# Expert weights loaded in the last four batches instead of one piece per batch, and a table cleared later, in an attention and mixture-of-experts kernel

## The chip, the cores and the metric

One core of one Trainium2 chip runs the whole program. The metric is device time in microseconds (us), the median of repeated executions. The engines are PE (TensorE, matmul), DVE (VectorE), ACT (ScalarE), POOL (GpSimd) and SP (SyncE, which here does nothing but issue DMAs). All DMAs share 16 DMA engines. Three issuers feed them: SP (queue q1 in the profile), POOL (q0) and ACT (q10).

## The reference

Sixteen batches of 128 rows by 512 features. First a cross attention whose queries and keys are laid out feature first (8 heads of 16 features, so that the 512 positions attend to each other), then a layer norm and a mixture of 8 experts in which each of the 2048 rows goes through the one expert that its router picks.

```python
x = x + tanh(g_xattn[0]) * xattn(layernorm(x), ctx, ctx)
#   per head: qk = einsum('bdm,bdn->bmn', q, k) / sqrt(16); sm = softmax(qk)
#             ret = einsum('bmn,bcn->bcm', sm, v)
x = x + tanh(g_ffn[0]) * ffn(layernorm(x), wg, W, b)
#   probs = softmax(xt @ wg); idx = argmax(probs); gate = probs[idx]
#   out[n] = gate[n] * (W[idx[n]] @ xt[n] + b[idx[n]])
```

The expert weights `W` are 8 x 512 x 512 float32, 8 MB in all.

## The kernel before

**Two stages.** The attention runs batch by batch, 0 to 15. After it the rows are grouped by expert into 23 slots of 128 rows, and each slot is gathered, multiplied with its expert's weights (`expert`, L1439) and scattered to the output. The first slot's work begins while batch 15 ends.

**A batch in the attention.** PE runs eight steps k. In a step it computes scores for the exponentials of this batch (`scores`, L1355), scores of the next batch for its maxima (`scores_for_max`, L1336, read by DVE in L947), and the product with the values (`values`, L1378, eight matmuls a step). ACT takes the exponentials (L848) and casts of the inputs of the batch three ahead (`cast_high`, L797, and others). Queries and keys are split into three bfloat16 parts, which POOL stores to DRAM in one 768 KB DMA a batch (`parts_dram`, L573) and SP loads back as stacks (L362, L369). The negated maxima ("shift") enter the query stack as three extra rows; half g = 0 of them is loaded by SP (L414), half g = 1 by POOL (`load_shift`, L627). Step k = 4 of a batch is the first that needs half g = 1. ACT's cast for batch 3 waits until the parts of batch 2 have landed in DRAM, since it writes into the same buffer.

**The softmax sums** go through DRAM: ACT takes them out (L830, L838), DVE inverts them (L978), SP stores them (`store_recips`, L395) and spreads them over the partitions (`spread_recips`, L406), POOL multiplies (L585, L597, L601), and DVE takes the statistics of the sum for the second layer norm (`stats2`, L1000). In batches 14 and 15 the inversion stays on the chip.

**What sets the order.** Every engine has its own program, written out by hand, and takes its instructions in order; semaphores tie them. `rounds` emits batches 0 and 1, a loop over batches 2 to 7, and batches 8 to 15 written out. On SP a wait holds back every DMA that stands behind it.

**What the change touches.** All of it is on SP. The weights arrive in 16 pieces of 512 KB (`load_weight`, L420): piece 0 at the start, and in each later batch one piece, which stands between the store of the inverted sums and their spread. PE waits for all 16 once, after the last attention product:

```python
            pe.wait_ge(w_loaded, 16 * NB)
            turn_slot(1, turned_bank(1))
```

`clear_table` (L426, 1024 KB) fills the table of slots with an "empty" mark; the first scatter into that table comes in batch 9. In batch 14 SP also loads the experts' biases (L493, four DMAs of 512 KB). The three DMAs of the shift on POOL come in `load_shift`, first thing after the maxima are split:

```python
                for t in range(NP):
                    pool.dma_start(q_stack[KS + t:KS + t + 1, B.p, g].rearrange("o j (c m) -> o (j c) m", c=NC),
                                 shift_parts[:, g, t]).then_inc(shift_in[g], 16)
```

Of the kernel before, what the change touches and what calls it, by code (L numbers as in the profile page):

```python
# [22 lines left out]
NB, ROWS, DM = 16, 128, 512  # L23
# [18 lines left out]
WIDE = 16  # L42
# [75 lines left out]
def wait(eng, sem, value):  # L118

    if not isinstance(value, int) or value > 0:  # L120
        eng.wait_ge(sem, value)


def stand_alone(eng):


    eng.nop(nofuse=True)
# [7 lines left out]
def by_transfer(B):  # L135

    return not isinstance(B.b, int) or B.b < TURNED


def build(nc, x_rows, x_perm, k_perm, v_t, w_t, wg_t, bias, g_attn, g_ffn, out):  # L140
    ctx = ExitStack()
    with ctx:
        def sb(name, shape, dt=F32):
            return ctx.enter_context(nc.sbuf_tensor(name, shape, dt))

        def sem(name):
            return ctx.enter_context(nc.semaphore(name))
# [3 lines left out]
        table_dram = nc.dram_tensor("table_dram", [NE * CAP, WIDE], I32, kind="Internal").ap()  # L151
# [21 lines left out]
        none_i = sb("none_i", [128, 256], I32)  # L173
        wg_sb = sb("wg_sb", [128, NC, NE])
        w_sb = sb("w_sb", [128, NC, NE, DM])
# [81 lines left out]
        table_set = sem("table_set")  # L257
# [4 lines left out]
        w_loaded = sem("w_loaded")  # L262
# [5 lines left out]
        pool_const = sem("pool_const")  # L268
# [38 lines left out]
        POOL_CONSTS = 15  # L307
# [29 lines left out]
        def _(sp):  # L337
            def load_rows_keys(B):
                wait(sp, rest_ready, B.b * 2)
                if not isinstance(B.b, int):  # L340
                    stand_alone(sp)
                sp.dma_start(xp_in[:], x_perm[bass.ds(B.b, 1)].rearrange("o p m -> (o p) m")).then_inc(xk_in, 16)
                sp.dma_start(k_in[:], k_perm[bass.ds(B.b, 1)].rearrange("o p m -> (o p) m")).then_inc(xk_in, 16)

            def load_values(B):
                wait(sp, v_ready, B.b)
                if not isinstance(B.b, int):
                    stand_alone(sp)
                sp.dma_start(v_in[:].rearrange("p c g j d -> p (c g j d)"),
                             v_t[bass.ds(B.b, 1)].rearrange("o p m -> (o p) m")).then_inc(v_loaded, 16)  # L350

            def load_residual(B):
                wait(sp, low_added if not B.known(NB - 1) else x1_done, B.b)
                if not isinstance(B.b, int):
                    stand_alone(sp)
                sp.dma_start(x_in[:], x_rows[bass.ds(B.b, 1)].rearrange("o p m -> (o p) m")).then_inc(x_loaded, 16)
# [15 lines left out]
            def load_stack(B, g):  # L372

                wait(sp, parts_out, B.b * 16)
                if not isinstance(B.b, int):
                    stand_alone(sp)
                wait(sp, scores_ready, B.b * (2 * STEPS) + (STEPS * (g + 1) - 4 * STEPS))
                if not isinstance(B.b, int):
                    stand_alone(sp)
                load_query_stack(B, g)  # L380
                load_key_stack(B, g)
# [6 lines left out]
            def store_recips(B, g):  # L388

                wait(sp, recips_in[g], B.b * (16 * NJ))  # L390
                if not isinstance(B.b, int):
                    stand_alone(sp)
                sp.wait_ge(sums_inverted[g], B.b + 1)
                stand_alone(sp)
                sp.dma_start(recip_dram[g].rearrange("j (t c) -> (j t) c", c=DM // 32), sums[:, g]).then_inc(recips_out[g], 16)  # L395

            def spread_recips(B, g):

                wait(sp, (low_added, x1_done)[g], B.b)
                if not isinstance(B.b, int):  # L400
                    stand_alone(sp)
                sp.wait_ge(recips_out[g], B.b * 16 + 16)
                stand_alone(sp)
                for j in range(NJ):
                    at = 32 * j + g * DH
                    sp.dma_start(scale[at:at + DH, g], recip_dram[g, j].partition_broadcast(DH)).then_inc(recips_in[g], 16)  # L406
# [7 lines left out]
                    sp.dma_start(q_stack[KS + t:KS + t + 1, B.p, g].rearrange("o j (c m) -> o (j c) m", c=NC),  # L414
                                 shift_parts[:, g, t]).then_inc(shift_in[g], 16)

            def load_weight(B):

                n = NC * NE * DM // NB
                sp.dma_start(w_sb[:].rearrange("p c e n -> p (c e n)")[:, bass.ds(B.b * n, n)],  # L420
                             w_t[bass.ds(B.b, 1)].rearrange("o p n -> (o p) n")).then_inc(w_loaded, 16)

            def clear_table():

                sp.wait_ge(pool_const, POOL_CONSTS)
                sp.dma_start(table_dram.rearrange("(k h p) o -> k h (p o)", h=WIDE // 2, p=256 // WIDE),  # L426
                             none_i[:].unsqueeze(1).to_broadcast([128, WIDE // 2, 256])).then_inc(table_set, 16)

            def store_record(B):
                sp.wait_ge(xn2_ready, B.b + 1)  # L430
                stand_alone(sp)
                sp.dma_start(recs_dram[bass.ds(B.b * ROWS, ROWS)], rec[:, B.p]).then_inc(rec_out[B.p], 16)
# [24 lines left out]
            sp.wait_ge(pads_in, 16)  # L457
            load_shift(Batch(0, 0), 0)
            load_rows_keys(Batch(1, 1))
            clear_table()  # L460
            load_weight(Batch(0, 0))

            def emit(B, prev, prev2, nxt, prep):
                if prev and nxt:
                    load_stack(B.plus(1), 1)
                if prev and by_transfer(B.plus(-1)):
                    store_recips(B.plus(-1), 1)
                    load_weight(B)
                    spread_recips(B.plus(-1), 1)
                elif B.known(NB - 1):  # L470
                    load_weight(B)
                if prev and nxt:
                    load_values(B.plus(1))
                if prev2:
                    store_record(B.plus(-2))
                load_residual(B)
                if B.known(0):
                    sp.wait_ge(dve_const, DVE_CONSTS)
                if not isinstance(B.b, int) or B.b + 2 < NB:
                    load_stack(B.plus(2), 0)  # L480
                if not B.known(NB - 1):
                    load_shift(B.plus(1), 0)
                if not isinstance(B.b, int) or B.b + 4 < NB:
                    load_rows_keys(B.plus(4))
                if by_transfer(B):
                    store_recips(B, 0)
                    spread_recips(B, 0)
                if B.known(NB - 2):
                    for g in range(NG):
                        sp.wait_ge(scores_ready, B.b * (2 * STEPS) + STEPS * (g + 1))  # L490
                        for s in range(2):
                            at = (s * NG + g) * 2 * DM
                            sp.dma_start(biases[:, at:at + 2 * DM], bias[at:at + 2 * DM].partition_broadcast(128)  # L493
                                         ).then_inc(bias_in, 16)

            rounds(sp, emit)
            store_record(Batch(7, 0))
# [1071 lines left out]
```

## Time and profile before

| | us |
|---|---|
| median of 3 runs | 549.38 |
| lowest and highest | 549.28 and 552.78 |
| the profiled execution | 549.38 |
| its span in the profile | 547.5 |
| PE busy | 498.9 (91%) |
| DVE busy | 435.2 (79%) |
| ACT busy | 348.4 (64%) |
| POOL busy | 344.3 (63%) |

The span runs from the first to the last instruction that the profile shows; 1.9 us of the execution lie around it. The start takes until about 42 us, batch 0 until about 72, and then a batch takes between 24.3 and 26.2 us. Batch 15 begins at about 421 us and the slots fill the rest.

### The profile page before, as it was taken

The page shows a single profiled execution, that of the slowest core. Times are in us where ns is not written, and L with a number is a line of the kernel's source. Part 1 is how long each engine was busy: PE and PEld are TensorE (multiplying, and loading weights), DVE is VectorE, ACT ScalarE, POOL GpSimd, SP SyncE. Part 2 cuts the span into 40 slices and gives each one's busy share as a digit, 9 for nine tenths or more (in the row PEclk, how much of TensorE's full clock was granted, in tenths as well). Part 3 has the DMA queues.
Part 4 walks back from the last instruction along what each step waited for, and adds up shares of the span by engine and source line. Part 5 has one row for each costly group of instructions (what it writes and reads, how often), then busy time and mean ns, then how long its engine had stood idle before and what let it go on. Part 6 is the DMA issues. An engine that isn't in the chain of part 4 may idle for free.

```text
span 547.5 us, 10106 instructions
## 1 busy us (share of the span) xinstructions
PE 498.9 (91%) x2580; PEld 177.2 (32%) x2580; DVE 435.2 (79%) x851; ACT 348.4 (64%) x428; POOL 344.3 (63%) x531
## 2 busy tenths in 40 slices
PE   0387999999999999999999999998998989899993
PEld 0012223333323333333323233333333244345451
DVE  5897789898999989899989989899998857334341
ACT  3223878888887888888887878886867831111110
POOL 7535377667676777767667688885466546644541
PEclk9999899999999999999999999999999999999998
DMA  4787356676666757676667756655554635643310
GB/s 137 224 179 231 77 156 179 169 224 183 196 194 180 213 171 196 199 231 176 189 195 184 208 176 188 203 159 166 148 163 131 208 139 189 194 138 126 113 59 0
DMA packets 51760, 92.96 MB, mean 170 GB/s; under 512 B 22898, under 2 KB 24946, under 8 KB 51688
## 3 DMA queue, kind: packets, MB, share of 16 engines
q1 hardware_dynamic: 36624, 67.33, 43.3%
q0 software_dynamic: 10560, 24.93, 13.9%
q10 hardware_dynamic: 4536, 0.23, 0.6%
q8 instruction: 17, 0.28, 0.2%
q14 instruction: 23, 0.19, 0.1%
HBM read 68.96 MB, written 28.41 MB: 178 GB/s over the span
## 4 chain that ended last, share of the span: by engine, by line
PE 49%; DMA 14%; SPq 9%; DVE 8%; POOL 7%; issue 5%; ACT 3%; ACTq 1%; POOLq 0%; another core or an unknown queue 0%; DVEq 0%
PE ps_pv L1378 13%; PE ps_ring L1336 12%; PE ps_scores L1355 11%; PE ps_scores L1439 10%; DMA recip_dram<-sums 4%; SPq L369 3%; SPq L406 3%; DMA sums<-high_num 3%; DVE neg_max L947 2%; DMA parts_dram<-prep 2%; DMA scale<-recip_dram 2%; SPq L362 2%; ACT probs L848 2%; DVE neg_max L1192 2%; ACTq L838 1%
## 5 line engine op out<-in xcount | busy, mean ns | idle before, releaser
L947 DVE TENSOR_REDUCE neg_max<-ps_ring 128x1 f32<-128x512 f32 x480 | 306.8, 681 | 28.0 <-PE ps_ring L1336 27.1
L848 ACT ACTIVATE probs<-ps_scores 128x1024 f32<-128x1024 f32 x256 | 251.3, 1023 | 59.1 <-PE ps_scores L1355 52.6
L1336 PE MATMUL ps_ring<-stacks 96*128 96x512 bf16 x480 | 167.0, 384 | 4.0 <-DVE neg_max L947 3.8
L1355 PE MATMUL ps_scores<-stacks 128*128 128x512 bf16 x512 | 153.9, 383 | 4.8 <-ACT probs L848 3.7
L1378 PE MATMUL ps_pv<-probs,v_ones 128*32 128x512 f32 x992 | 132.2, 605 | 1.2 <-DVE scale L984 1.2
L1336 PEld LDWEIGHTS ps_ring<-stacks 96*128 96x128 bf16 x480 | 46.5, 97 | 155.7 <-DVE neg_max L947 111.2
L1439 PE MATMUL ps_scores<-w_sb,f_xt 128*128 x184 | 83.5, 595 | 1.9 <-issue 1.0
L1355 PEld LDWEIGHTS ps_scores<-stacks 128*128 128x128 bf16 x512 | 48.1, 100 | 56.5 <-ACT probs L848 16.7
L824 ACT COPY f_xt<-ps_scores 128x512 f32<-128x512 f32 x22 | 12.9, 587 | 71.1 <-PE ps_scores L1422 57.6
L1439 PEld LDWEIGHTS ps_scores<-w_sb,f_xt 128*128 128x128 f32 x184 | 33.1, 190 | 35.3 <-issue 35.3
L565 POOL TENSOR_TENSOR prep<-prep 128x512 f32<-128x512 f32 x30 | 34.6, 1158 | 14.8 <-ACT prep L797 14.8
L676 POOL DMA_INDIRECT recs<-recs_dram,token_cols x23 | 23.7, 1029 | 29.0 <-DVE y_outs L1160 14.3
L1454 PE MATMUL ps_scores<-stacks 96*128 96x512 bf16 x32 | 16.4, 621 | 25.6 <-DVE up_to L925 20.2
L610 POOL CAST shift_parts<-shift 16x128 bf16<-16x128 f32 x32 | 9.0, 282 | 44.9 <-DVE shift L954 44.8
L571 POOL TENSOR_TENSOR prep<-prep 128x512 bf16<-128x512 f32 x30 | 34.1, 1156 | 3.1 <-ACT prep L802 3.1
L1378 PEld LDWEIGHTS ps_pv<-probs,v_ones 128*32 128x32 f32 x992 | 19.6, 108 | 41.0 <-issue 34.3
L797 ACT CAST prep<-prep 128x512 bf16<-128x512 f32 x32 | 19.7, 617 | 18.5 <-DMA prep<-k_perm 13.5
L597 POOL TENSOR_TENSOR high_num<-high_num,scale 128x512 f32<-128x512 f32 x14 | 17.8, 1274 | 21.2 <-DMA scale<-recip_dram 21.1
L627 POOL DMA_DIRECT2D stacks<-shift_parts x48 | 24.7, 517 | 9.1 <-POOL shift_parts L618 9.1
L1160 DVE SCALAR_TENSOR_TENSOR prep<-ps_scores,gate_cols,recs 128x512 f32<-128x512 f32 x11 | 8.3, 751 | 23.6 <-PE ps_scores L1439 23.6
L1160 DVE SCALAR_TENSOR_TENSOR y_outs<-ps_scores,gate_cols,recs 128x512 f32<-128x512 f32 x12 | 9.0, 747 | 20.2 <-PE ps_scores L1439 20.1
L802 ACT CAST prep<-prep 128x512 bf16<-128x512 f32 x32 | 19.8, 618 | 4.2 <-DVE prep L1166 2.7
(144 smaller groups left out, 491.4 us busy)
## 6 DMA issues: line engine op xcount, KB each, us to landing
stacks<-parts_dram SPq DMA_DIRECT2D x224, 64.0 KB, 3.1
parts_dram<-prep POOLq DMA_DIRECT2D x15, 768.0 KB
w_sb<-w_t SPq DMA_DIRECT2D x16, 512.0 KB
recs_dram<-rec SPq DMA_DIRECT2D x16, 512.0 KB
stacks<-parts_dram SPq DMA_DIRECT2D x32, 192.0 KB, 3.2
prep<-x_perm SPq DMA_DIRECT2D x16, 256.0 KB, 2.8
prep<-k_perm SPq DMA_DIRECT2D x16, 256.0 KB, 2.9
v_in<-v_t SPq DMA_DIRECT2D x16, 256.0 KB, 2.9
```

The lines of the kernel that those rows point to most:

```text
L565: nc.gpsimd.tensor_tensor(resid[:, s], src[:], parts[:, s, 0], ALU.subtract).then_inc(rest_ready, 1)
L571: nc.gpsimd.tensor_tensor(parts[:, s, 2], resid[:, s], parts[:, s, 1], ALU.subtract).then_inc(low_ready, 1)
L627: pool.dma_start(q_stack[KS + t:KS + t + 1, B.p, g].rearrange("o j (c m) -> o (j c) m", c=NC), shift_parts[:, g, t]).then_inc(shift_in[g], 16)
L676: pool.indirect_dma_start(recs_in[r], None, recs_dram[0:stored], bass.IndirectOffsetOnAxis(ap=token_cols[:, phase, col:col + 1], axis=0), ...
L797: nc.scalar.copy(parts[:, s, 0], src[:]).then_inc(high_cast, 1)
L802: nc.scalar.copy(parts[:, s, 1], resid[:, s]).then_inc(mid_cast, 1)
L848: nc.scalar.activation(probs[:, k % 2, 2 * jp:2 * jp + 2], ps_scores[:, jp], ACT.Exp).then_inc(exp_done, 1)
L947: nc.vector.tensor_reduce(neg_max[:, g, j, c:c + 1], ps_ring[:, SLOT[tile]], AX.X, ALU.max, negate=True).then_inc(ring_free, 1)
L1336: nc.tensor.matmul(ps_ring[:, SLOT[tile]], q_stack[0:KS, into.p, g, j, c * 128:(c + 1) * 128], k_stack[0:KS, into.p, g, j], start=True, st ...
L1355: last = nc.tensor.matmul(ps_scores[:, jp, j % 2], k_stack[0:KA, B.p, g, j, c * 128:(c + 1) * 128], q_stack[0:KA, B.p, g, j], start=True, ...
L1378: last = nc.tensor.matmul(into[32 * j:32 * j + 32], v_ones[:, B.p, c, g, j], probs[:, k % 2, j], start=c == 0, stop=c == NC - 1)
L1439: last = nc.tensor.matmul(bank, f_xt[:, s % 2, c], w_sb[:, c, bass.ds(e, 1)].rearrange("p o n -> p (o n)"), start=c == 0, stop=c == NC - 1)
```

## The change

The 16 weight pieces are no longer spread over the batches. Batches 0 to 11 load none. In batch 12 SP loads pieces 0 and 1, in batch 13 pieces 2 and 3 and, at its end, 4 and 5, in batch 14 pieces 6 to 9, and in batch 15 pieces 10 to 15. The clearing of the table moves from the start to the end of batch 1. No other engine's program changes.

```diff
-            def load_weight(B):
+            def load_weights(first, pieces):
 
                 n = NC * NE * DM // NB
-                sp.dma_start(w_sb[:].rearrange("p c e n -> p (c e n)")[:, bass.ds(B.b * n, n)],
-                             w_t[bass.ds(B.b, 1)].rearrange("o p n -> (o p) n")).then_inc(w_loaded, 16)
-
-            def clear_table():
-
-                sp.wait_ge(pool_const, POOL_CONSTS)
-                sp.dma_start(table_dram.rearrange("(k h p) o -> k h (p o)", h=WIDE // 2, p=256 // WIDE),
-                             none_i[:].unsqueeze(1).to_broadcast([128, WIDE // 2, 256])).then_inc(table_set, 16)
+                for piece in range(first, first + pieces):
+                    sp.dma_start(w_sb[:].rearrange("p c e n -> p (c e n)")[:, piece * n:(piece + 1) * n], w_t[piece]
+                                 ).then_inc(w_loaded, 16)
...
             load_rows_keys(Batch(1, 1))
-            clear_table()
-            load_weight(Batch(0, 0))
 
             def emit(B, prev, prev2, nxt, prep):
...
                     store_recips(B.plus(-1), 1)
-                    load_weight(B)
                     spread_recips(B.plus(-1), 1)
-                elif B.known(NB - 1):
-                    load_weight(B)
                 if prev and nxt:
                     load_values(B.plus(1))
+                if B.known(NB - 4):
+                    load_weights(0, 2)
+                if B.known(NB - 3):
+                    load_weights(2, 2)
+                if B.known(NB - 2):
+                    load_weights(6, 4)
+                if B.known(NB - 1):
+                    load_weights(10, 6)
                 if prev2:
                     store_record(B.plus(-2))
...
+                if B.known(NB - 3):
+                    load_weights(4, 2)
                 if B.known(NB - 2):
...
+                if B.known(1):
+                    sp.wait_ge(pool_const, POOL_CONSTS)
+                    sp.dma_start(table_dram.rearrange("(k h p) o -> k h (p o)", h=WIDE // 2, p=256 // WIDE),
+                                 none_i[:].unsqueeze(1).to_broadcast([128, WIDE // 2, 256])).then_inc(table_set, 16)
```

Three places on SP, as its DMAs stand in a row. Line numbers of the changed kernel are a few lower behind L430 (L420 is L421 there, L432 is L427). The first place is the end of the start, before:

```order
L414 DMA stacks<-shift_parts 1x16x128 x3
L342 DMA prep<-x_perm 128x512
L343 DMA prep<-k_perm 128x512
L426 DMA table_dram<-none_i 1024x1x256
L420 DMA w_sb<-w_t 128x1024
L356 DMA x_in<-x_rows 128x512
L369 DMA stacks<-parts_dram 16x2048 x6
```

and now:

```order
L414 DMA stacks<-shift_parts 1x16x128 x3
L342 DMA prep<-x_perm 128x512
L343 DMA prep<-k_perm 128x512
L356 DMA x_in<-x_rows 128x512
L369 DMA stacks<-parts_dram 16x2048 x6
```

The 1024 KB of the table and the 512 KB of piece 0 no longer stand ahead of batch 0's `x_in`. The second place is the end of batch 1 (the branch is the loop's), now:

```order
L414 DMA stacks<-shift_parts 1x16x128 x3
L342 DMA prep<-x_perm 128x512
L343 DMA prep<-k_perm 128x512
L395 DMA recip_dram<-sums 128x16
L406 DMA scale<-recip_dram 16x512 x4
L497 DMA table_dram<-none_i 1024x1x256
L322 UNCONDITIONAL_BRANCH
```

The clearing follows the spread of batch 1's low half there, where nothing stood. The third place is batches 14 and 15, before:

```order
L395 DMA recip_dram<-sums 128x16
L420 DMA w_sb<-w_t 128x1024
L406 DMA scale<-recip_dram 16x512 x4
L349 DMA v_in<-v_t 128x512
L432 DMA recs_dram<-rec 128x1024
L356 DMA x_in<-x_rows 128x512
L414 DMA stacks<-shift_parts 1x16x128 x3
L493 DMA stacks<-bias 128x1024 x4
L420 DMA w_sb<-w_t 128x1024
L432 DMA recs_dram<-rec 128x1024
L356 DMA x_in<-x_rows 128x512
```

and now:

```order
L395 DMA recip_dram<-sums 128x16
L406 DMA scale<-recip_dram 16x512 x4
L349 DMA v_in<-v_t 128x512
L421 DMA w_sb<-w_t 128x1024 x4
L427 DMA recs_dram<-rec 128x1024
L356 DMA x_in<-x_rows 128x512
L414 DMA stacks<-shift_parts 1x16x128 x3
L493 DMA stacks<-bias 128x1024 x4
L421 DMA w_sb<-w_t 128x1024 x6
L427 DMA recs_dram<-rec 128x1024
L356 DMA x_in<-x_rows 128x512
```

Batch 14 issues four pieces where one stood, and batch 15 six where one stood, straight behind the four of the biases.

## Rows read from the trace of the kernel before

**Rows 1.** Windows: stretch, its us, busy per engine, PE clock, DMA share, GB/s.
```profile
246.10:270.60 24.50, 24.50 (x143) 8.37 (x143) 22.32 (x42) 20.70 (x25) 17.53 (x28) 1.00 0.66 192
```

**Rows 2.** Chain that ended last, at the start: start us, us, what.
```profile
42.81 10.54 DMA parts_dram<-prep
```

**Rows 3.** Timeline of ACT in batch 0, the cast for batch 3.
```profile
53.43 0.62 ACT L797 CAST prep<-prep 128x512 bf16<-128x512 f32 x1 [4.90 <-DMA parts_dram<-prep]
```

**Rows 4.** Timeline of PE in batch 0, the value products of steps 0 to 2.
```profile
47.71 1.06 PE L1378 MATMUL ps_pv<-probs,v_ones 128*32 128x512 f32 x8
...
50.69 1.07 PE L1378 MATMUL ps_pv<-probs,v_ones 128*32 128x512 f32 x8
...
58.13 1.13 PE L1378 MATMUL ps_pv<-probs,v_ones 128*32 128x512 f32 x8
```

**Rows 5.** Timeline of SP at the end of the start.
```profile
41.18 0.62 SPq L426 DMA_DIRECT2D table_dram<-none_i  x1
41.84 0.66 SPq L420 DMA_DIRECT2D w_sb<-w_t  x1
42.55 1.03 SPq L356 DMA_DIRECT2D x_in<-x_rows  x1
```

**Rows 6.** Windows around that store; columns as in group 1.
```profile
42.00:44.00 2.00, 1.81 (x5) 0.54 (x5) 1.60 (x3) 0.50 (x1) 1.43 (x2) 1.00 1.01 349
44.00:46.00 2.00, 1.54 (x7) 0.54 (x6) 1.57 (x3) 1.55 (x2) 0.00 (x0) 1.00 1.02 307
...
54.00:56.00 2.00, 0.97 (x3) 0.34 (x4) 0.00 (x0) 2.00 (x4) 1.15 (x1) 0.73 0.00 0
56.00:58.00 2.00, 2.00 (x6) 0.49 (x4) 0.88 (x2) 2.00 (x3) 0.00 (x0) 0.50 0.00 0
```

**Rows 7.** Timeline: the previous 768 KB store, and the SP load that waited for it.
```profile
21.43 1.10 POOL L573 DMA_DIRECT2D parts_dram<-prep  x1 [0.31 <-POOL prep L571]
...
26.86 3.09 SPq L369 DMA_DIRECT2D stacks<-parts_dram  x6
```

**Rows 8.** Timeline of batches 2 and 9: sums taken, inverted, and DVE's waits for POOL.
```profile
99.18 1.17 ACTq L838 DMA_DIRECT2D sums<-high_num  x2
...
103.61 0.24 DVE L978 RECIPROCAL sums<-sums 128x16 f32<-128x16 f32 x1
...
114.07 0.69 DVE L1000 BATCH_NORM_STATS2 st<-rec 128x6 f32<-128x512 f32 x1 [0.34 <-POOL rec L601]
...
287.32 0.69 DVE L1000 BATCH_NORM_STATS2 st<-rec 128x6 f32<-128x512 f32 x1 [0.98 <-POOL rec L601]
```

**Rows 9.** Timeline of SP at the end of batch 14 and in batch 15.
```profile
417.78 2.00 SPq L493 DMA_DIRECT2D stacks<-bias  x4
419.82 0.75 SPq L420 DMA_DIRECT2D w_sb<-w_t  x1
420.67 0.89 SPq L432 DMA_DIRECT2D recs_dram<-rec  x1
```

**Rows 10.** Timeline of POOL in batch 15: the three DMAs of the shift.
```profile
424.64 1.65 POOL L627 DMA_DIRECT2D stacks<-shift_parts  x3 [0.57 <-POOL shift_parts L618]
```

**Rows 11.** Us to landing of POOL's shift: batch 15's three, and the page's median of 48.
```profile
DMA to landing us min/median/max: 4.2/4.3/4.7
...
stacks<-shift_parts POOLq DMA_DIRECT2D x48, 4.0 KB, 2.5
```

**Rows 12.** Chain that ended last, in batch 15.
```profile
425.79 4.70 DMA stacks<-shift_parts
...
430.53 1.04 PE ps_scores L1355 x4
...
439.44 2.30 another core or an unknown queue
```

**Rows 13.** Windows in batch 15; columns as in group 1.
```profile
421.00:423.00 2.00, 2.00 (x14) 0.53 (x13) 1.14 (x7) 2.00 (x3) 0.58 (x2) 1.00 0.94 199
...
425.00:427.00 2.00, 2.00 (x16) 0.47 (x13) 1.72 (x12) 1.29 (x2) 1.68 (x4) 1.00 1.00 399
427.00:429.00 2.00, 1.94 (x12) 0.23 (x4) 1.93 (x5) 1.97 (x3) 1.13 (x1) 1.00 0.80 296
429.00:431.00 2.00, 1.74 (x16) 0.56 (x16) 1.83 (x5) 1.50 (x3) 0.00 (x0) 1.00 0.18 58
```

**Rows 14.** Timeline of PE: the first expert product.
```profile
442.97 3.69 PE L1439 MATMUL ps_scores<-w_sb,f_xt 128*128 x8 [0.88 <-ACT f_xt L824]
```

## The prediction

> **What bounds the kernel now.** I read the page first: PE is busy 91% of the span, so in the attention a batch costs what PE needs. The windows by batch bear it out: batch 8 has 24.50 us of PE work in 24.50 us, while the DMA engines are 66% busy [rows 1]. DMA bandwidth is spare in the middle, so 16 weight pieces spread over 16 batches cost little there, and taking them away can give little. What matters is where a DMA ends the wait of an engine, so I went through the chain that ended last and the timelines for the two ends of the kernel. Two DMAs stand on it that the change can reach.
>
> The first is the store of batch 2's parts: issued at 42.81, 10.54 us long on the chain [rows 2], and ACT waits 4.90 us for it with a cast [rows 3]. PE feels it: its value products start at 47.71 and 50.69, 2.98 apart, and the next only at 58.13 [rows 4]. The second is batch 15's shift, issued by POOL in 424.64 to 426.29 [rows 10], of which the last DMA takes 4.70 us to land, and PE's scores of step 4 start at 430.53, right behind it [rows 12].
>
> Both are DMAs of POOL's queue, and both came while SP's queue had a backlog. Ahead of the store SP had issued the table's 1024 KB, 512 KB of weights and 256 KB of `x_in` [rows 5], and the engines were full at 349 and 307 GB/s [rows 6]. The store before it, of the same size, was issued at 21.43, and the load that waits for it went at 26.86, 5.4 us later [rows 7]. Ahead of the shift stood 2 MB of biases, a weight piece and a record [rows 9]; it landed after 4.2 to 4.7 us instead of the usual 2.5 [rows 11], just when the engines ran empty (399 GB/s, then 296, then 58 [rows 13]). **My reading: what POOL issues is served behind all that SP has issued before it.**
>
> **The change part by part**, against the profiled execution's own 549.38 us (547.5 of span and 1.9 around it), which is also the median of the runs.
>
> *The start.* Without table and weights the store has 1536 KB less ahead of it. At 307 to 349 GB/s these are 1.57 MB, 4.5 to 5.1 us, and 10.54 less that is 5.4 to 6.0, which agrees with the 5.4 of the store before [rows 7]. It lands at 48.2 to 48.9; ACT came free at 53.43 - 4.90 = 48.53 [rows 3], so the wait falls to 0.4 at most. What is late next is PE itself: at 2.98 a step, step 2's product comes at 53.67 instead of 58.13, a gain of 4.46 [rows 4]. The half clock that PE had behind its gap (0.73, then 0.50 [rows 6]) is inside that number. Bounds: 3.5 (another wait of ACT or POOL shows up) and 4.9. I take **-4.4**.
>
> *The middle.* The weight issue in SP's program is hidden while SP waits for the store of the sums, but the spread's DMAs are served behind its 512 KB, 1.3 us at 399 GB/s [rows 13]. POOL, and behind it DVE's statistics, get their input up to 1.3 us sooner. DVE waits there in three batches only, 0.34 us (two such) to 0.98 [rows 8], 1.7 in all. The rest is hidden under PE. Bounds 0 and -1.7; I take half, **-0.8**.
>
> *The table at the end of batch 1.* 1.05 MB at 307 to 349 GB/s occupy the engines for 3.0 to 3.4 us from about 99. ACT's small DMAs of the sums are issued from 99.18 on, and DVE inverts them at 103.61 without a wait [rows 8]; DVE's maxima queue behind that instruction, and PE behind the maxima. The last sums would be served behind the table and land some 1 us late. SP's own later DMAs move by 0.62 us, the issue of the table [rows 5], which the statistics' wait of 0.34 passes on. Bounds 0 (the last sums come after the table anyway) and 3.4. I take **+1.0**, the nearer to the lower end since the sums are taken over 2.5 us.
>
> *Batches 12 to 14.* Pieces 0 to 9 come behind the spread and the values, and drain (512 KB in 1.3 us, four in 5.3) before the next small DMA of POOL or ACT is issued. Only pieces 4 and 5 stand close ahead of the sums of batch 13. Bounds 0 and 1.3; I take **+0.2**.
>
> *Batch 15.* This is the part that costs. Six pieces are issued from 419.82 on, behind the biases. Issue takes 0.43 us on an idle queue and 0.75 to 0.89 there [rows 9], so all six are out by about 425, before POOL's shift is ready. Five more pieces than before are 2.62 MB, 6.6 us at 399 GB/s [rows 13]. The shift lands at 430.5 + 6.6 = 437.1, and PE's step 4 moves by as much: +6.6. PE has then stood still for 7 us; behind a gap of 3 us its clock showed 0.73 and 0.50 for some 3 us [rows 6], and at half clock PE's 2.1 us a step become more than ACT's 1.95. That is another 1.2 (bounds 0 and 2). Against it, ACT's 2.30 us before the first expert [rows 12] end in nothing that I can name, and a part may vanish: -0.3 (bounds 0 and -2.3). POOL's read of the slots waits in the same backlog, but its gathers move by less than PE does. The weights themselves are in time: the engines run empty at about 436, and PE asks for them before 442.97, which moves too [rows 14]. I take **+7.5**, bounds 5 and 9.
>
> Sum: 549.4 - 4.4 - 0.8 + 1.0 + 0.2 + 7.5 = **552.9 us**, 0.6% slower.
>
> **The rule that speaks against my reading.** If the DMA engines took turns between the queues, the shift's 4 KB DMAs would pass the weights: batch 15 would cost +0.5 (they share the engines for a moment), the table +0.3, and the sum would be 549.4 - 4.4 - 0.8 + 0.3 + 0.2 + 0.5 = 545.2. Against this stand the 10.54 us of a store that needed 5.4 [rows 2, 7] and the 4.2 to 4.7 us of a 4 KB DMA [rows 11]; for it, that ACT's sums of batch 1 land in time although SP is issuing loads then [rows 8]. The Trainium skill, page "DMA: Bandwidth & Descriptors", section "Queues, rings and completion order", says just this: each engine goes round robin between the queue rows that have work, a packet at a time. By that rule the trace should have shown the store starting amid the table, and it does not.
>
> **The rivals.**
> - *Turns between the queues*, 545.2 us, as above.
> - *SP cannot issue six pieces into a full queue.* The issues grew from 0.43 to 0.89 us [rows 9]. If they grow on to the time that a piece takes to drain, about 1.3 us or more, only some two extra pieces stand ahead of the shift: 1.05 MB, 2.6 us, with 0.8 for the clock. 549.4 - 4.4 - 0.8 + 1.0 + 0.2 + 3.4 = 548.8. The trace has no longer backlog than the biases, so it speaks for neither.
> - *The backlog drains slowly* (the slower side). In 421 to 423, with biases in flight, the engines moved only 199 GB/s though 94% busy [rows 13]. If the weights kept to 296, the stall would be 8.9 instead of 6.6, and at 199 it would be 13.2: 555.2 to 559.5. It decides against the kernel by over 1% below about 300 GB/s. Against it: 425 to 427 held weights and ran at 399.
>
> **How the numbers follow.** My forecast has 0.57, with a range of its own from 550.5 to 555.5. Turns between queues 0.15, a full queue 0.13, slow draining or a start that gives nothing back 0.12, the rest 0.03. The range that should hold 8 in 10 reaches from 545.5, which takes in a good part of the queues' turns and the full queue, to 556.0. About 1% is what a measurement of this kernel can tell from no change (543.9 to 554.9). Faster by more needs the start's gain and more than the middle has: 0.03. Slower by more: slow draining, and the upper end of my own case, 0.20. Within 1%: 0.77.
>
> **What would show each step right or wrong.** At the start: ACT's cast of batch 3 without a wait, PE's third value product near 53.7, and no clock below 1.00 there. In the middle: batches of 24.5 us, and DVE's statistics without waits. In batch 2: a wait of DVE's inversion for the sums. In batch 15: shift DMAs landing 10 us or more after their issue, a PE gap of 6 to 7 us ahead of step 4, a full DMA window until about 432 (everything is 4 us earlier there), and a PE clock below 1.00 after it. If the shift lands in 5 us, the main term is wrong, and the kernel is faster than before. If ACT waits for the store at the start as before, the first term is.

## The result, and the profile after

| | before | after |
|---|---|---|
| median of 17 runs each, us | 550.67 | 559.63 |
| lowest and highest, us | 546.97 and 554.19 | 553.67 and 564.23 |
| the profiled execution, us | 549.38 | 557.37 |
| its span, us | 547.5 | 555.6 |

The changed kernel is **slower by 1.5%**: the ratio of the times is 1.0153, with a 95% interval of 1.0127 to 1.0179. It leaves out the four executions of the changed kernel that were over 1.5% above its fastest one, which the medians include. The forecast was 552.9 us in a range of 545.5 to 556.0. The direction was right, the size was not, and the place was not either.

To see where the time went, I cut both traces at the instruction with which ACT takes out the high half of each batch's sums (`high_num`). The windows between these cuts are the batches. The first three rows are batches 2, 12 and 13 of the kernel before; the columns are those of [rows 1].

```profile
98.42:123.16 24.74, 24.57 (x143) 8.33 (x143) 22.48 (x42) 20.75 (x25) 17.58 (x28) 1.00 0.67 186
...
347.11:371.43 24.32, 24.32 (x143) 8.36 (x143) 22.36 (x42) 20.80 (x26) 20.59 (x32) 1.00 0.62 178
371.43:397.56 26.13, 24.68 (x143) 8.35 (x143) 24.00 (x46) 18.30 (x22) 11.53 (x21) 1.00 0.51 144
```

And after, the same three batches:

```profile
94.29:121.58 27.29, 24.68 (x140) 8.30 (x143) 22.35 (x42) 20.86 (x25) 17.56 (x28) 1.00 0.66 191
...
343.47:374.46 30.99, 26.97 (x140) 8.69 (x143) 22.49 (x42) 21.01 (x25) 21.74 (x35) 0.89 0.59 166
374.46:402.58 28.12, 24.99 (x140) 8.45 (x143) 23.86 (x45) 18.41 (x22) 10.35 (x18) 1.00 0.52 138
```

Batch 12, in which only two weight pieces are issued, went from 24.32 to 30.99 us. Its DMA share is lower than before, 0.59 against 0.62: a mean over a batch doesn't show this trouble. The whole difference of 8.1 us between the spans of these two executions, piece by piece:

| stretch | predicted | after minus before |
|---|---|---|
| start, to batch 1 | -4.4 | -4.2 |
| batches 1 and 2 (late table) | +1.0 | +2.6 |
| batches 3 to 11 | -0.8 | -2.1 |
| batches 12, 13, 14 | +0.2 | +6.7, +2.0, +0.6 |
| batch 15 to the first expert product | +7.5 | +2.9 |
| the slots | 0 | -0.4 |

The last two rows come from the first expert product, at 442.97 before [rows 14] and 451.52 after, which is 19.7 and 22.6 us behind the begin of batch 15 (423.25 and 428.89).

**The start** went as forecast. These are the same instructions as in [rows 3, 4]: ACT's cast stands without a wait, and PE's third value product comes at 53.99.

```profile
49.17 0.62 ACT L801 CAST prep<-prep 128x512 bf16<-128x512 f32 x1
...
53.99 1.06 PE L1382 MATMUL ps_pv<-probs,v_ones 128*32 128x512 f32 x8
```

And the stretch in which PE's clock had shown 0.73 and 0.50 [rows 6] now shows 1.00:

```profile
54.00:56.00 2.00, 2.00 (x14) 0.65 (x14) 1.75 (x3) 1.61 (x4) 0.47 (x1) 1.00 0.39 105
56.00:58.00 2.00, 2.00 (x14) 0.44 (x11) 2.00 (x5) 1.79 (x2) 0.69 (x1) 1.00 0.15 45
```

**Batch 2** holds the wait that was forecast for the table's place, and it is longer: where DVE inverted the sums without a wait [rows 8], it waits.

```profile
103.08 0.25 DVE L982 RECIPROCAL sums<-sums 128x16 f32<-128x16 f32 x1 [3.33 <-DMA sums<-high_num]
```

**Batch 12** holds the surprise. The timeline of SP, ACT, DVE and PE there:

```profile
354.09 0.91 SPq L421 DMA_DIRECT2D w_sb<-w_t  x2
355.09 0.38 SPq L427 DMA_DIRECT2D recs_dram<-rec  x1
355.51 0.43 SPq L356 DMA_DIRECT2D x_in<-x_rows  x1
356.04 4.11 SPq L369 DMA_DIRECT2D stacks<-parts_dram  x6
...
356.60 0.61 ACTq L834 DMA_DIRECT2D sums<-low_num  x1
...
361.59 1.78 SPq L414 DMA_DIRECT2D stacks<-shift_parts  x3
...
364.61 0.25 DVE L982 RECIPROCAL sums<-sums 128x16 f32<-128x16 f32 x1 [2.13 <-DMA sums<-low_num]
...
369.15 1.03 PE L1359 MATMUL ps_scores<-stacks 128*128 128x512 bf16 x2 [2.44 <-DMA stacks<-shift_parts]
```

ACT sends the low sums at 356.60, and DVE can go on at 364.61. SP sends its half of the next shift from 361.59 on, 12 KB in all; counted from the begin of the batch that is 1.3 us later than before (18.1 against 16.8), since the two issues of the weights stand ahead and the stacks' issues take longer. For these three DMAs, the view of their line gives the us to landing (min, median, max), before:

```profile
DMA to landing us min/median/max: 2.3/2.6/3.0
```

and after:

```profile
DMA to landing us min/median/max: 5.3/5.3/6.3
```

The windows of that stretch show the DMA engines full from 359 to 367, and PE falling to half clock (2.4 to 1.2 GHz, 0.50 of full speed) behind the gap and working at it until about 375:

```profile
357.00:359.00 2.00, 2.00 (x14) 0.49 (x13) 2.00 (x4) 1.99 (x3) 1.82 (x4) 1.00 0.35 123
359.00:361.00 2.00, 2.00 (x15) 0.61 (x13) 2.00 (x5) 1.61 (x2) 1.17 (x3) 1.00 1.00 405
361.00:363.00 2.00, 1.95 (x12) 0.70 (x8) 1.45 (x3) 1.61 (x3) 1.85 (x3) 1.00 1.14 310
363.00:365.00 2.00, 1.27 (x10) 0.16 (x8) 0.39 (x2) 1.86 (x3) 1.70 (x3) 1.00 1.03 163
365.00:367.00 2.00, 1.04 (x5) 0.51 (x5) 2.00 (x4) 0.25 (x1) 1.73 (x3) 1.00 0.94 273
367.00:369.00 2.00, 0.00 (x0) 0.00 (x0) 0.20 (x1) 0.34 (x1) 0.98 (x1) 0.73 0.67 221
369.00:371.00 2.00, 1.85 (x5) 0.73 (x6) 0.35 (x1) 0.78 (x1) 0.00 (x0) 0.50 0.04 15
```

Read the last columns together: at full share, from 359 on, they move 405, 310, 163 and 273 GB/s. What comes behind the weights is the record, `x_in` and the stacks. The stretch was nearly full without the weights, too. These are the windows before in which the record, `x_in` and the stacks of batch 12 went (the batch began 3.6 us later there):

```profile
361.00:363.00 2.00, 2.00 (x14) 0.56 (x13) 2.00 (x5) 1.62 (x3) 1.77 (x5) 1.00 0.95 282
363.00:365.00 2.00, 2.00 (x14) 0.46 (x12) 2.00 (x5) 1.99 (x3) 1.23 (x4) 1.00 0.89 205
```

So there was little room for 1 MB more just there. That isn't all of it: from 357 to 359 the engines were busy for 0.35 only, although both pieces, the record and `x_in` had been issued. The pieces landed 5.6 us after their issue (median), where 1 MB at 399 GB/s takes 2.6. The other two kernels with this block in batch 12 have such a lull too (a stretch of 1 us at 0.45 in each, "The weights alone" and "Ten pieces in batch 15" below), and batch 11 with a single piece in this place has none. Its cause stays open.

Batches 13 and 14 show the same in small, in the chain that ended last (start us, us, what):

```profile
389.47 7.75 DMA sums<-low_num
...
405.18 4.94 DMA sums<-high_num
...
422.16 4.22 DMA stacks<-shift_parts
```

**Batch 15**, the part that was to cost 7.5 us. Six pieces go out from 425.55 to 429.54, POOL issues the three DMAs of its shift from 430.32 on, and PE waits for them:

```profile
425.55 3.99 SPq L421 DMA_DIRECT2D w_sb<-w_t  x6
...
430.32 1.64 POOL L631 DMA_DIRECT2D stacks<-shift_parts  x3 [0.57 <-POOL shift_parts L622]
...
437.05 0.81 PE L1359 MATMUL ps_scores<-stacks 128*128 128x512 bf16 x3 [1.09 <-DMA stacks<-shift_parts]
```

PE's step 4 starts 6.73 us after POOL's first issue; before, 5.89 us (424.64 to 430.53, [rows 10, 12]). That is 0.8 us more, not 6.6. And yet the DMA engines stayed full for another 4 us, until about 441, with PE's clock at 1.00:

```profile
435.00:437.00 2.00, 0.96 (x12) 0.28 (x6) 1.55 (x3) 1.19 (x3) 0.14 (x1) 1.00 1.02 408
437.00:439.00 2.00, 1.95 (x12) 0.47 (x12) 0.00 (x0) 1.53 (x2) 0.89 (x3) 1.00 1.07 408
439.00:441.00 2.00, 1.93 (x13) 0.28 (x11) 1.26 (x8) 1.97 (x3) 0.00 (x0) 1.00 0.93 369
```

POOL's shift overtook what was left of the backlog. So did POOL's next DMA, the list of the slots' rows, though with more delay: it is on the chain with 6.81 us, where it landed after 3.6 us before. Through it the gather comes later, for which PE waits before it can start the first expert:

```profile
432.73 6.81 DMA slot_tokens<-table_dram,slot_block
```

```profile
450.53 0.63 PE L1426 MATMUL ps_scores<-identity,recs 128*128 128x128 f32 x4 [2.47 <-DMA recs<-recs_dram,token_cols]
```

### The profile page after: what moved, and what is told of

It is laid out like the page before. It is cut to its first block, busy times and chain, and to the rows that moved or that the text cites. A ratio compares the mean times of both kernels' runs of the same rounds, so it can differ in the third digit from the quotient of the medians.

```text
span 555.6 us, 10053 instructions
## 1 busy us (share of the span) xinstructions
PE 498.3 (90%) x2539; PEld 177.6 (32%) x2580; DVE 436.1 (78%) x851; ACT 349.5 (63%) x428; POOL 343.9 (62%) x531
## 4 chain that ended last, share of the span: by engine, by line
PE 62%; DVE 15%; DMA 10%; issue 4%; SPq 2%; ACT 2%; POOL 2%; ACTq 2%; POOLq 0%; DVEq 0%; another core or an unknown queue 0%
PE ps_pv L1382 17%; PE ps_ring L1340 17%; PE ps_scores L1359 14%; PE ps_scores L1443 10%; DVE neg_max L951 4%; DVE neg_max L1196 3%; DMA sums<-high_num 2%; DMA slot_tokens<-table_dram,slot_block 2%; DMA stacks<-shift_parts 2%; ACTq L842 2%; DMA sums<-low_num 1%; PE ps_scores L1426 1%; PE ps_ring L1345 1%; PE ps_ring L1402 1%; DMA recs<-recs_dram,token_cols 1%
## 5 line engine op out<-in xcount | busy, mean ns | idle before, releaser
L1359 PE MATMUL ps_scores<-stacks 128*128 128x512 bf16 x471 | 145.4, 384 | 8.3 <-DMA stacks<-shift_parts 3.5
L801 ACT CAST prep<-prep 128x512 bf16<-128x512 f32 x32 | 19.7, 616 | 13.6 <-DMA prep<-k_perm 13.5
```

Source lines behind the costliest of these rows:

```text
L801: nc.scalar.copy(parts[:, s, 0], src[:]).then_inc(high_cast, 1)
L1359: last = nc.tensor.matmul(ps_scores[:, jp, j % 2], k_stack[0:KA, B.p, g, j, c * 128:(c + 1) * 128], q_stack[0:KA, B.p, g, j], start=True, ...
```

## The experiments

The first four ask which part of the change costs what, the fifth what holds POOL's shift in batch 15, and the last two look for a better kernel. The first and the last diff stand against the kernel before, the others against the changed one. Every ratio is to the kernel before as it was timed beside them: its median was 549.58 us beside the first four and 552.50 beside the last three, so their times in us are not to be compared across. The stretches are cut as above. A single execution's batch varies by a microsecond or so from one execution to the next (batch 15 with the same six pieces took 19.2, 21.3, 21.1 and 23.0 us), so I lean on the waits that end in a named DMA, and on the timed ratios.

### The table alone

```diff
             load_rows_keys(Batch(1, 1))
-            clear_table()
             load_weight(Batch(0, 0))
...
                                          ).then_inc(bias_in, 16)
+                if B.known(1):
+                    clear_table()
```

> The kernel before, with one part of the change: the table is cleared at the end of batch 1; the weight pieces stay one per batch. Theory: the start gives back about 4.2 us (batch 1 begins at about 70 instead of 73.9) less the 1.3 us that weight piece 0 still keeps ahead of the store, so 3 to 4; batch 2 pays about 2.6 in a wait of the vector engine for the sums; 1 us or less in all, a ratio of 0.997 to 1.000, and batches 12 to 15 are as before. Rival: the loss at the end comes from the whole program being shifted against the DMA queues and not from the weights; then batches 12 to 14 grow here too, by several us, and the ratio is above 1.005.

Measured: 548.92 us (547.17 to 551.13), a ratio of 0.9985 to the kernel before, interval 0.9958 to 1.0012. The start gave 4.3 us, and batch 2 took 27.21 instead of 24.74: DVE waited there for the last sums.

```profile
102.22 0.25 DVE L979 RECIPROCAL sums<-sums 128x16 f32<-128x16 f32 x1 [2.81 <-DMA sums<-high_num]
```

Batches 12 to 15 took what they took before (24.40 the 12th). So the table's new place takes back more than half of what the start gives, and the loss of the changed kernel lies in the weights.

### The weights alone

```diff
             load_rows_keys(Batch(1, 1))
+            sp.wait_ge(pool_const, POOL_CONSTS)
+            sp.dma_start(table_dram.rearrange("(k h p) o -> k h (p o)", h=WIDE // 2, p=256 // WIDE),
+                         none_i[:].unsqueeze(1).to_broadcast([128, WIDE // 2, 256])).then_inc(table_set, 16)
...
-                if B.known(1):
-                    sp.wait_ge(pool_const, POOL_CONSTS)
-                    sp.dma_start(table_dram.rearrange("(k h p) o -> k h (p o)", h=WIDE // 2, p=256 // WIDE),
-                                 none_i[:].unsqueeze(1).to_broadcast([128, WIDE // 2, 256])).then_inc(table_set, 16)
```

> The other part alone: the weight pieces as in the changed kernel, the table cleared at the start as before. Theory: start up to 1.3 us faster (piece 0 is gone from it), middle about 2 us faster, batches 12 to 14 about 9 us slower, of them 6 to 7 in batch 12; sum +6, ratio about 1.010 to 1.014. Rival (shift of the whole program): batches 12 to 14 cost little here.

Measured: 556.36 us (four executions), ratio 1.0157 (1.0096 to 1.0218). The whole loss is here. Batch 12 took 27.77 us; DVE waited 0.92 us for the low sums, and PE for the same shift:

```profile
369.39 0.61 PE L1358 MATMUL ps_scores<-stacks 128*128 128x512 bf16 x2 [2.55 <-DMA stacks<-shift_parts]
```

The batches 3 to 11, which had lost their weights, were 1.4 us longer than before in this execution, while with the weights kept (the table alone) they were 0.8 shorter. So the -2.1 of these batches in the changed kernel isn't shown to come from the weights. The start again gave 4.2 us, though the table's 1 MB stood ahead of the store: without piece 0 alone, ACT waited 1.16 us instead of 4.90 [rows 3], and PE didn't feel it. With the table gone and piece 0 kept it was 1.09. Either removal alone is enough for the start. And DVE still waited for POOL in its statistics in three batches of this kernel (0.46, 0.70 and 0.55 us), though no weights come there.

### Batch 12 without its block

```diff
-                if B.known(NB - 4):
-                    load_weights(0, 2)
+                if B.known(NB - 6):
+                    load_weights(0, 1)
+                if B.known(NB - 5):
+                    load_weights(1, 1)
```

> The changed kernel, with pieces 0 and 1 loaded in batches 10 and 11 instead of both in batch 12. Theory (the two pieces of batch 12 stand ahead of the sums on the scalar engine's queue and of the shift on the sync engine's): batch 12 is back at 24.3 to 24.6 us instead of 31.0 and the kernel is 6 us faster than the changed one, ratio to before 1.001 to 1.006. Rival (the long batch 12 is a chance event of the profiled execution, or comes from the stack loads): batch 12 stays above 27 us or the time stays near the changed kernel's.

Measured: 554.40 us (four executions), ratio 1.0121 (1.0062 to 1.0181). The expected 1.001 to 1.006 was missed, though batch 12 came as expected. Batches 11 and 12:

```profile
320.33:347.10 26.77, 24.73 (x141) 8.28 (x143) 22.39 (x42) 20.80 (x26) 21.66 (x33) 1.00 0.68 190
347.10:371.42 24.32, 24.14 (x140) 8.37 (x143) 22.42 (x42) 20.70 (x26) 19.40 (x31) 1.00 0.54 153
```

Batch 12 is back at 24.32. But batch 11, with a single piece in the same place of its program, took 26.77 (25.0 before), and PE waited there too:

```profile
344.15 0.61 PE L1361 MATMUL ps_scores<-stacks 128*128 128x512 bf16 x2 [1.55 <-DMA stacks<-shift_parts]
```

One piece was there before as well. What differs in the program is that it stood ahead of the spread and the values then, and now stands behind them, close ahead of the record, the stacks and the shift. Half of the block costs part of the price; its place matters as well as its size.

### The same blocks behind the shift

```diff
                 if prev and nxt:
                     load_values(B.plus(1))
-                if B.known(NB - 4):
-                    load_weights(0, 2)
-                if B.known(NB - 3):
-                    load_weights(2, 2)
-                if B.known(NB - 2):
-                    load_weights(6, 4)
...
                     load_shift(B.plus(1), 0)
+                if B.known(NB - 4):
+                    load_weights(0, 2)
+                if B.known(NB - 3):
+                    load_weights(2, 2)
+                if B.known(NB - 2):
+                    load_weights(6, 4)
```

> The changed kernel, with the pieces of batches 12 (two), 13 (the first two) and 14 (four) issued behind that batch's load of the shift instead of ahead of record, residual, stacks and shift; same bytes in the same batches. Theory (place in the queue): the shift lands within 3 us, the vector engine's waits of about 2 us for the low sums go, batches 12 to 14 cost at most 2 us more than before instead of 9, ratio to before 0.998 to 1.004. Rival (bytes per batch, wherever they stand): the time stays within 2 us of the changed kernel.

Measured: 552.76 us, ratio 1.0053 (1.0027 to 1.0079), a little above the 0.998 to 1.004 that were expected and clearly below the changed kernel's 1.0153. This is the cleanest test of the place, since every byte stays in its batch. Batches 12 to 14:

```profile
345.78:370.11 24.33, 24.15 (x140) 8.37 (x143) 22.38 (x42) 20.80 (x25) 20.58 (x32) 1.00 0.64 173
370.11:395.38 25.27, 24.51 (x140) 8.37 (x143) 22.55 (x46) 18.30 (x22) 11.48 (x21) 1.00 0.60 185
395.38:423.30 27.92, 25.80 (x146) 8.39 (x148) 22.34 (x50) 18.16 (x21) 16.42 (x29) 0.94 0.55 165
```

The same 1 MB in batch 12, issued from 364.13 on instead of 354.09, costs nothing: the shift ahead of it lands after

```profile
DMA to landing us min/median/max: 2.7/2.9/3.1
```

and DVE inverts the low sums without a wait. The batch that stays long is 14, behind all four pieces of batch 13. Pieces 2 and 3, now behind the shift, stood directly ahead of the store of the inverted sums (L395, 8 KB). It landed after 3.85 us, where SP had gone on 1.5 us after its issue before, and held back on SP what stands behind it: the spread, pieces 4 and 5, which I had left at the end of batch 13, and the stacks. These came late for PE:

```profile
407.51 0.39 PE L1340 MATMUL ps_ring<-stacks 96*128 96x512 bf16 x1 [1.93 <-DMA stacks<-parts_dram]
```

### Ten pieces in batch 15

```diff
-                if B.known(NB - 2):
-                    load_weights(6, 4)
                 if B.known(NB - 1):
-                    load_weights(10, 6)
+                    load_weights(6, 10)
```

> The changed kernel, with the four pieces of batch 14 moved into batch 15, so that ten pieces stand there behind the biases instead of six, 2.1 MB more. Theory now (what POOL issues is held up only by a bounded part of SP's backlog): the last DMA of POOL's shift of batch 15 lands 5 to 6 us after its issue and PE waits 1 to 2 us for it, as with six pieces. Rival, the reading on record (all that SP issued earlier goes first): the landing moves by a further 5.2 us, and PE waits 6 us or more.

Measured: 560.91 us in a single execution. Four more pieces, 2 MB, are issued in batch 15, eight or nine of the ten ahead of POOL's shift, and PE waits for it as long as with six pieces, 1.12 us against 1.09:

```profile
426.58 5.92 SPq L421 DMA_DIRECT2D w_sb<-w_t  x10
...
431.62 1.64 POOL L629 DMA_DIRECT2D stacks<-shift_parts  x3 [0.57 <-POOL shift_parts L620]
...
438.38 0.81 PE L1357 MATMUL ps_scores<-stacks 128*128 128x512 bf16 x3 [1.12 <-DMA stacks<-shift_parts]
```

From POOL's first issue to step 4 it is 6.76 us, with six pieces 6.73. The list of the slots' rows was read 6.96 us after its issue (434.03 to 440.99), with six pieces 6.84 (432.73 to 439.57). In the runs with six pieces the first number is 6.4 to 6.7, but for the kernel with the blocks behind the shift, 7.7 (PE waited 2.08 us there, and its clock fell to 0.52); the second is 6.7 to 6.9 in all of them. So here the delay doesn't grow with SP's backlog. With that fell the reading on which the forecast's largest term rested.

Batch 12, with its block as in the changed kernel, took 31.49 us in this run, so its price is no accident of one execution. But the waits share it otherwise: DVE waited 3.88 us for the low sums, and PE 0.85 us for a stack and only 0.36 us for the shift.

### All blocks placed by hand

Against the changed kernel, pieces 0 and 1 stand behind the shift of batch 12, 2 to 5 behind that of 13, 6 to 9 where they were, and 10 to 15 behind a wait for POOL's shift; the lines that are added:

```diff
+                if B.known(NB - 1):
+                    sp.wait_ge(shift_in[1], 48 * NB)
+                    load_weights(10, 6)
                 load_residual(B)
...
                     load_shift(B.plus(1), 0)
+                if B.known(NB - 4):
+                    load_weights(0, 2)
+                if B.known(NB - 3):
+                    load_weights(2, 4)
```

> The changed kernel with every block of pieces put where no small DMA follows it: pieces 0 and 1 behind the shift of batch 12, 2 to 5 behind the shift of batch 13, 6 to 9 as they were in batch 14, and 10 to 15 behind a wait for POOL's shift of batch 15. Theory (place decides): the batches from 12 on cost at most 2 us more than before, all of the start's gain of 4.2 us stays, the late table of batch 2 costs 2.5: 549 +- 1.5, ratio 0.996 to 1.001. Rival (the last weights now come too late, at 441 us or after, or the gathers share the engines with them): the time from batch 15 to the end grows by 2 us or more and the ratio is above 1.003.

Measured: 555.32 us, ratio 1.0054 (1.0015 to 1.0093), not the 0.996 to 1.001 of the theory; the rival came true. Batch 12 took 24.61 and batch 13 25.12, but the four pieces of 13 ran into the stacks of 14, and its own four into the next shift (PE waits of 2.44 and 1.80 us, the batch 30.57). At the end, which took 4.6 us more than before (128.8 against 124.2 from the begin of batch 15), the weights themselves came late:

```profile
447.57 0.65 PE L1425 MATMUL ps_scores<-identity,recs 128*128 128x128 f32 x4 [2.08 <-DMA w_sb<-w_t]
```

In none of the arrangements tried here did 8 MB in four batches come free.

### The table in a gap, the weights as before

```diff
             load_rows_keys(Batch(1, 1))
-            clear_table()
             load_weight(Batch(0, 0))
...
                     sp.wait_ge(dve_const, DVE_CONSTS)
+                    sp.wait_ge(parts_out, 32)
+                    clear_table()
```

> The kernel before with one edit: the table is cleared in batch 0, behind a wait for the landing of batch 2's parts, where the DMA engines are idle. Theory: the start's gain of 4.2 us comes without the 2.5 us in batch 2; weights one per batch as before: 545 us, ratio 0.990 to 0.994. Rival (the table delays the stacks of batch 2 or a shift there, as it did in batch 2): batch 0 or 1 is longer by 2 us and the ratio is 0.996 or more.

Measured: 548.12 us (545.02 to 552.09), against 552.50 for the kernel before, ratio 0.9939 (0.9896 to 0.9982). It is the only version that beats the kernel before, and it beats the changed one. The table goes out at 48.73, behind the store of batch 2's parts, past the DMAs that hold up the start; the start gave 4.3 us, and batch 2 keeps its length:

```profile
94.24:119.19 24.95, 24.50 (x140) 8.34 (x143) 22.54 (x42) 20.74 (x26) 17.56 (x28) 1.00 0.63 178
```

In the profiled execution (552.09 us, the slowest of its runs) batches 4 and 9 took 26.8 us each. In batch 4 PE waited 0.94 us for a stack and 0.62 for a shift; why these came late is open. The 0.6% rests on the timed runs; this profile adds nothing to it.

## Why the prediction was wrong

**The start, -4.4: right.** Measured -4.2, with ACT's wait and the half clock gone. One thing in it was not as told. The working made the store's delay proportional to the bytes ahead of it. With the table's 1 MB still there and only piece 0's 512 KB gone, worth 1.5 to 1.7 us at those rates, ACT's wait should have been some 3.3 us, and was 1.16. Since PE gained as much then, it has about 1 us of slack there. What did follow the bytes is the store's first packet. By the packets of POOL's queue (in stretches of 0.1 us) it moved 5.4 us after the store's issue in the kernel before, 3.9 without piece 0, 2.3 without the table and 1.5 without both.

**The table in batch 1, +1.0: the mechanism was right, the size was not.** Measured +2.6, inside the bounds of 0 and 3.4. I leaned to the lower end since the sums are taken over 2.5 us. DVE waited 3.3 us for the last of them, and only the last counts (2.8 with the table alone).

**The middle, -0.8: not shown.** DVE's waits in its statistics [rows 8] are gone in the changed kernel's execution, as forecast. But the kernel with the weights alone changed has three of them, 1.71 us in all, as much as the kernel before: it isn't these weights alone that make them. Batches 3 to 11 were 2.1 us shorter, but so far apart are single executions that this proves nothing: without weights there they stood at -2.1, +1.4, -0.7, -1.8 and -0.3 against the kernel before, with them (the two kernels that move the table alone) at -0.8 and +3.9.

**Batches 12 to 14, +0.2: this is the step that failed.** I wrote that the pieces "drain (512 KB in 1.3 us, four in 5.3) before the next small DMA of POOL or ACT is issued", with an upper bound of 1.3. Measured +9.3. Three things were wrong in it. I took the rate of an empty stretch, 399 GB/s, for one in which the record, `x_in` and the stacks follow on SP's own queue and hold the engines at 0.89 to 0.95 already. The pieces had not drained before ACT's sums were issued, 2.5 us behind them: they landed after 5.6 us, and the sums moved their first packet 4.6 us after their issue (1.7 before). And I looked for small DMAs of POOL and ACT alone, not for SP's own: the next batch's half shift (L414) stands in order behind everything, and landed after 5.3 to 6.3 us instead of 2.3 to 3.0. DVE's wait for the low sums (2.13) delays PE first, PE's wait for the shift (2.44) follows, and then comes the half clock. Which of the two weighs more changes from run to run: 0.92 and 2.55 with the weights alone, 3.88 and 0.36 with ten pieces in batch 15. With the block behind the shift both were gone, and batch 12 took 24.33 us: that shows it.

**Batch 15, +7.5: this failed too, in the other direction.** "What POOL issues is served behind all that SP has issued before it" is wrong. PE's step 4 came 0.8 us later behind the shift's issue with up to 2.62 MB more ahead of it, and no later in the run with ten pieces, of which eight or nine stood ahead. The rival "turns between the queues" had priced batch 15 at +0.5, near the 0.8 of this wait, though not the 2.9 of the whole stretch. The Trainium skill, page "DMA: Bandwidth & Descriptors", section "Queues, rings and completion order", says that an engine goes round robin between queue rows, a packet at a time. The trace agrees with this for the second half of the delay alone: from 434.1 on POOL's packets moved between SP's, with more of SP's to come. This rival's own time, 545.2, was further off than mine, since it held the same +0.2 for batches 12 to 14. The other 2.1 us up to the first expert product run through the list of the slots' rows, which took 6.8 us instead of 3.6 (the first gather started 8.3 us after the list's issue instead of 6.0), and which the prediction dismissed in half a sentence ("its gathers move by less than PE does"). In the other kernels with six pieces ahead of POOL's shift the stretch from batch 15 to the first expert product grew by 1.0 to 3.7 us.

Plain turns are not what the first half of the delay shows. For the store at the start, issued at 42.81 in the kernel before, the packets of the queues (packets, MB, share of the engines) from 43 to 48 are SP's alone:

```profile
q1 hardware_dynamic: 1177, 1.51, 105.4%
```

The same holds in the changed kernel's batch 15 from POOL's issue at 430.32 to 434, and then POOL's packets come, here until 437:

```profile
q1 hardware_dynamic: 423, 1.54, 102.7%
...
q0 software_dynamic: 96, 0.01, 2.7%
```

So the 10.54 us of the store [rows 2] were read rightly: SP's bytes went first. What was wrong is to take the same for a backlog of any size. The first packet of POOL's shift in batch 15 moved 3.2 to 4.1 us after its issue in the three kernels with one piece there, 3.8 to 4.4 with six, and 3.9 with ten. With none ahead, in the kernel placed by hand, it was 1.2. This fits a bounded part of SP's backlog that goes first, with turns behind it. No run tested what sets the bound.

**The sum.** Two errors of +9.1 and -4.6 stood against each other. The forecast's 552.9 was 6.7 below the median and 4.5 below the profiled execution, and the direction came right by luck, with the wrong batch as its reason. (1.3 of the 6.7 are the kernel before itself, whose median moved from 549.38 to 550.67.) The slowest rival, slow draining of batch 15 with 555.2 to 559.5, came near the time, but not by its mechanism: from 429 to 439 the engines ran at 399 to 420 GB/s.

## What to carry to other kernels

In this kernel a bulk load cost time where a small DMA that an engine soon waits for came behind it before it had drained, on its own queue or on another. It cost nothing where that DMA had slack: with the block behind the shift of batch 12 the store of the inverted sums came later too, and the batch took 24.33 us. Look at the DMA share in the 2 us slices around its place, not in the batch. Move bulk behind the last small latency-critical DMA of a round, and count the issuing queue's own small DMAs too, those of the next step included: in batch 13 the block behind the shift stood ahead of the store of the inverted sums, and the stacks came late. Bulk on SP's queue delayed POOL's small DMAs in batch 15 by a bounded time (their first packet moved 3.2 to 4.4 us after the issue); on SP's own queue 1 MB ahead, and what follows it, made the shift land 3 us later.

## What the runs showed of the hardware that I had not expected

- Small DMAs of POOL's queue are delayed the same by six pieces on SP's queue and by ten, and for more than half of that time not one of their packets moves. PE's step 4 came 6.73 and 6.76 us after the shift's issue (5.89 before), and the slots' list was read 6.84 and 6.96 us after its own (landed after 3.6 before).
- ACT's queue was held by the 1 MB on SP's as well. In batch 12 the 8 KB of low sums moved their first packet 4.6 us after their issue instead of 1.7, and DVE, which waited for them, went on 8.0 us after their issue. SP's store of the inverted sums behind them took 5.8 us to land instead of 2.0.
- Behind the two pieces of batch 12 the DMA engines were busy for 0.35 only in 357 to 359, with more than 1 MB issued and not yet moved.
- At full DMA share the engines moved between 163 and 420 GB/s: 399 to 420 from 429 to 439 with weights under way in batch 15, 163 to 310 in batch 12 once the stacks followed. The share tells whether there is room, the bytes don't.
